# Attention values as the stationary operand, reciprocal sums turned instead of contexts, and a new order of the pairs

**Trace summary.** One profiled execution on the slowest core, in us unless ns is written; L12 is line 12 of the kernel. 1 busy time (PEld: TensorE's weight loads), 2 busy tenths in 40 slices (PEclk: granted clock), 3 DMA queues, 4 the chain that ended last, 5 costly groups with the idle time before them and its releaser, 6 DMA issues.

```text
span 2097.2 us, 49684 instructions
## 1 busy us (share of the span) xinstructions
PE 1845.0 (88%) x14389; PEld 1619.5 (77%) x14390; DVE 1257.5 (60%) x4522; ACT 885.6 (42%) x2903; POOL 716.4 (34%) x774
## 2 busy tenths in 40 slices
PE   4599999999999994878898989999997888888888
PEld 2266899999997773558887888899995777777777
DVE  4534444444455545767777776666663666666667
ACT  2212344444442223225555555555552444444444
POOL 0155000000008863036565655300004555455552
PEclk9789999999999997759999999999997999999999
DMA  9611011111101102101111111366661111111110
GB/s 348 266 36 39 23 35 38 37 35 35 35 28 31 31 18 92 67 25 43 65 42 64 41 64 38 99 200 196 196 199 48 39 41 39 33 40 40 39 40 25
DMA packets 154508, 149.34 MB, mean 71 GB/s; under 512 B 17043, under 2 KB 134486, under 8 KB 154198
## 3 DMA queue, kind: packets, MB, share of 16 engines
q1 hardware_dynamic: 131828, 100.99, 14.9%
q0 software_dynamic: 21760, 46.18, 7.5%
q10 hardware_dynamic: 866, 1.52, 0.2%
HBM read 70.95 MB, written 77.66 MB: 71 GB/s over the span
## 4 chain that ended last, share of the span: by engine, by line
PE 62%; DVE 15%; issue 9%; another core or an unknown queue 6%; ACT 5%; DVEq 1%; DMA 1%; ACTq 0%; SPq 0%; POOL 0%; POOLq 0%
PE ps_y L833 7%; PE ps_y L891 4%; PE ps_up L882 4%; PE ps_t L1040 4%; PE ps_up L1117 4%; PE ps_t L1134 3%; PE ps_up L1016 3%; PE ps_y L1029 3%; PE ps_rec L846 3%; PE ps_rec L848 3%; PE ps_t L851 3%; ACT probs L720 3%; PE ps_t L849 3%; DVE negmax L1614 2%
## 5 line engine op out<-in xcount | busy, mean ns | idle before, releaser
L720 ACT ACTIVATE probs<-ps_up,negmax 128x256 f32<-128x256 f32 x512 | 242.2, 489 | 431.7 <-DVE negmax L1614 324.5
L548 POOL DMA_INDIRECT rows_g<-ys_dram,slot x256 | 248.2, 970 | 475.5 <-DMA ys_dram<-slots_y 242.6
L536 POOL DMA_INDIRECT xs_dram<-xn_tok,slot x256 | 251.6, 983 | 271.0 <-DVE slot L1502 95.5
L1040 PE MATMUL ps_t<-v_sb,probsT 128*128 128x64 f32 x2048 | 274.5, 278 | 12.4 <-DVE ctx_sb L1597 8.2
L1040 PEld LDWEIGHTS ps_t<-v_sb,probsT 128*128 128x128 f32 x2048 | 256.0, 196 | 24.9 <-issue 17.4
L1614 DVE TENSOR_REDUCE negmax<-ps_up 128x2 f32<-128x512 f32 x256 | 164.9, 686 | 140.4 <-remote 88.7
L1029 PE MATMUL ps_y<-misc,probs 128*128 128x128 f32 x1024 | 173.2, 294 | 72.3 <-ACT probs L720 71.9
L833 PE MATMUL ps_y<-zeros 128*128 128x512 bf16 x752 | 222.4, 385 | 0.0
L1380 DVE SCALAR_TENSOR_TENSOR mixn<-ps_rec,cols_sb,th_r 128x16 f32<-128x16 f32 x256 | 59.9, 234 | 258.6 <-ACT th_r L606 119.9
L1029 PEld LDWEIGHTS ps_y<-misc,probs 128*128 128x128 f32 x1024 | 114.2, 146 | 109.1 <-ACT probs L720 90.4
L1016 PE MATMUL ps_up<-kT,qT 64*128 64x256 f32 x1536 | 134.4, 310 | 39.4 <-DVE kT L1570 24.7
(11 more groups left out here) (245 smaller groups left out, 4475.7 us busy)
## 6 DMA issues: line engine op xcount, KB each, us to landing
xs_dram<-zeros SPq DMA_DIRECT2D x52, 512.0 KB, 5.4
xn_tok<-xs_dram SPq DMA_DIRECT2D x88, 256.0 KB, 2.8
ys_dram<-slots_y SPq DMA_DIRECT2D x84, 256.0 KB, 2.4
slots_x<-xs_dram SPq DMA_DIRECT2D x41, 128.0 KB, 2.1
ys_dram<-slots_y SPq DMA_DIRECT2D x40, 128.0 KB, 1.8
gate<-w_gate SPq DMA_DIRECT2D x1, 5120.0 KB, 19.6
down<-w_down SPq DMA_DIRECT2D x8, 640.0 KB
w_sb<-w POOLq DMA_DIRECT2D x16, 256.0 KB, 4.6
```

The lines of the kernel that those rows point to most:

```text
L536: nc.gpsimd.indirect_dma_start(xs_dram, bass.IndirectOffsetOnAxis(ap=slot[:, n, k:k + 1], axis=0), xn_tok[:, n, :], None).then_inc(scatter ...
L548: nc.gpsimd.indirect_dma_start(rows_g[:, i % 16, :], None, ys_dram, bass.IndirectOffsetOnAxis(ap=slot[:, i // TOPK1, i % TOPK1:i % TOPK1 + ...
L720: nc.scalar.activation(probs[:, a, i, :], ps_s[a][:, T * i:T * i + T], ACT.Exp, bias=negmax[:, a, i:i + 1], accum_out=sums[:, j % 4, i, a: ...
L1040: last = nc.tensor.matmul(ps_ctx[:, P * i + HD * a:P * i + HD * a + HD], probsT[:, a, kc, P * i:P * i + P], v_sb[:, j % 2, kc, HD * a:HD * ...
```

**Timings so far.**

| what | value |
|---|---|
| time, median of 3 | 2103.23 us (2101.32 to 2103.77) |
| profiled execution, its own time | 2099.03 us |
| span of its trace | 2097.2 us |
| TensorE busy | 1845.0 us (88%) |
| VectorE busy | 1257.5 us (60%) |
| ScalarE busy | 885.6 us (42%) |
| GpSimd busy | 716.4 us (34%) |
| granted TensorE clock | 0.946 of full |

**Computes.**

```python
q, k, v = proj(wq, bq), proj(wk, bk), proj(wv, bv)      # (16, 16 heads, 256, 64)
scores = jnp.einsum('bhqd,bhkd->bhqk', q, k) * scale
attn = jax.nn.softmax(scores, axis=-1)
ctx = jnp.einsum('bhqk,bhkd->bhqd', attn, v)
ctx = ctx.transpose(0, 2, 1, 3).reshape(b, s, HEADS * HEAD_DIM)
return jnp.einsum('bsd,hd->bsh', ctx, wo) + bo
```

**Change tried.**

- Value products: instead of the turned probabilities as stationary operand (128 columns) and 64 columns of values streamed, the 64 columns of values are stationary and the 256 columns of turned probabilities are streamed. Head 0 goes to partitions 0 to 63 of the result, head 1 to 64 to 127: the context comes out turned already.
- The context's turn and its copy to SBUF go. Instead the reciprocal sums, spread over 64 columns for each head, are turned on TensorE and copied by ScalarE, and VectorE multiplies by the turned tile into `ctxT`.
- ScalarE copies the turned probabilities of both heads; VectorE copied one of them before.
- Queries and keys are made two pairs ahead, after the turn of the first head's probabilities; the order of the calls changes on TensorE, ScalarE and VectorE.
- VectorE's side work comes two rows at a time, in two places of a pair.
- GpSimd waits before every second gather for the next turned head, where it waited before every fourth.

```diff
-                    if i % 4 == 2:
-                        pool.wait_ge(tr_done, 2 * (HB * PAIRS + (i - 16) // 4) + 1)
+                    if i % 2 == 0:
+                        pool.wait_ge(tr_done, 2 * HB * PAIRS + (i - 16) // 2)
...
     def attend(b, x, first):      # ScalarE
         for j in range(PAIRS):
             p = b * PAIRS + j
-            for a in range(2):
-                ... exps of head a
-                if a == 0:
-                    probs_out(h - 1, ...); copy_inputs; ctx_out(p - 2, ...)
-                    qk_out(p + 1, (j + 1) % PAIRS, x, ...)
+            early = first and j == 0
+            qk_out(p + 1, (j + 1) % PAIRS, x, not early)
...
+            if not early:
+                rsums_out(p - 1, not (first and j == 1))
+                probs_out(p - 1, 1, not (first and j == 1))
+            exps(p, j, 0, not early)
+            exps(p, j, 1, not early)
+            probs_out(p, 0, not early)
...
+            def turn_rsums(p, last_v):      # TensorE
+                pe.wait_ge(recip_done, p + 1)
+                pe.wait_ge(v_ready, last_v)
+                for i in range(2):
+                    last = nc.tensor.transpose(ps_v[:, T + P * i:T + P * i + P],
+                                               rsums[:, i, :, :].rearrange("p a d -> p (a d)"), ident)
+                last.then_inc(rsums_turned, 1)
...
-                for i in range(2):
-                    for kc in range(2):
-                        last = nc.tensor.matmul(ps_ctx[:, P * i + HD * a:P * i + HD * a + HD],
-                                                probsT[:, a, kc, P * i:P * i + P],
-                                                v_sb[:, j % 2, kc, HD * a:HD * a + HD],
+                for kc in range(2):
+                    for a in range(2):
+                        last = nc.tensor.matmul(ps_ctx[HD * a:HD * a + HD, 0:T],
+                                                v_sb[:, j % 2, kc, HD * a:HD * a + HD], probsT[:, a, kc, :],
                                                 start=(kc == 0), stop=(kc == 1))
...
                     both_scores(j)
-                    for a in range(2):
-                        turn_probs(h - 1, ...); values(h - 2, ...)
-                        a == 0: turn_ctx(p - 2, ...); qk_mm(..., p + 1, x)
-                        a == 1: v_mm_(..., p + 1, x, ...); project(p - 2, ...)
+                    if not early:
+                        turn_rsums(p - 1, p + 1 + x)
+                        turn_probs(p * 2 - 1, p - 1, 1, not (first and j == 1))
+                    if not (first and j < 2):
+                        project(p - 2, (j - 2) % PAIRS, None if first else b)
+                    if not early:
+                        pe.wait_ge(rsumsT_ready, p)
+                    v_mm_(b + (j + 1) // PAIRS, (j + 1) % PAIRS, p + 1, x)
+                    if not early:
+                        values(p - 1, (j - 1) % PAIRS, x, not (first and j == 1))
+                    turn_probs(p * 2, p, 0, not early)
+                    qk_mm(b + (j + 2) // PAIRS, (j + 2) % PAIRS, p + 2, x)
...
+            def invert_sums(p, j):      # VectorE
+                dve.wait_ge(exp_done, p * 4 + 4)
+                V.reciprocal(rsums[:, :, :, :].rearrange("p i a d -> p (i a) d"),
+                             sums[:, j % 4, :, :].rearrange("p i a -> p (i a)").unsqueeze(2).to_broadcast([P, 4, HD])).then_inc(recip_done, 1)
+
+            def normalise(p):
+                dve.wait_ge(pv_done, p + 1)
+                dve.wait_ge(rsumsT_ready, p + 1)
+                V.tensor_tensor(ctxT[:, :], ps_ctx[:, 0:T], rsumsT[:, :], ALU.mult).then_inc(normed, 1)
...
-                    for k in range(4): side work; probs_out(p * 2, ...)
                     qk_low(p + 1, (j + 1) % PAIRS, x)
...
+                    side_work(b, j, x, (0, 1))
+                    if not early:
+                        normalise(p - 1)
+                    values_out(p + 1, (j + 1) % PAIRS, x, not early)
+                    invert_sums(p, j)
+                    side_work(b, j, x, (2, 3))
```

More of the change, by code:

```diff
@@ L204, in build @@
         sums = sb("sums", [P, 4, 2, 2])
-        rsums = sb("rsums", [P, 2, 2])
-        ctx_sb = sb("ctx_sb", [P, 2, P])
+        rsums = top8[:, :, :].rearrange("p n k -> p (n k)").rearrange("p (i a d) -> p i a d", i=2, a=2)
+        rsumsT = sb("rsumsT", [P, T])
         ctxT = sb("ctxT", [P, 2 * P])
@@ L321, in build @@
         normed = sem("normed")
-        ctxt_done = sem("ctxt_done")
-        ctxT_ready = sem("ctxT_ready")
+        rsums_turned = sem("rsums_turned")
+        rsumsT_ready = sem("rsumsT_ready")
         out_done = sem("out_done")
@@ L680, in qk_out @@
             def qk_out(p, j, x, waits):
-                act.wait_ge(q_mm, p + 1 + x)
+                act.wait_ge(q_mm, p + 1 + 2 * x)
                 if waits:
@@ L687, in qk_out, with probs_out @@
                     .then_inc(qk_high, 1)
-            def probs_out(h, waits):
-                act.wait_ge(tr_done, h + 1)
+            def probs_out(p, a, waits):
+                act.wait_ge(tr_done, p * 2 + a + 1)
                 if waits:
[L693 to L702, removed]
+                    act.wait_ge(pv_done, p)
+                nc.scalar.copy(probsT[:, a, :, :].rearrange("p c t -> p (c t)"), ps_y[:, a, :]) \
+                    .then_inc(pt_copied[a], 1)
             def gate_y1(m):
@@ L709, in gate_y1, with rsums_out, exps @@
                                      ACT.Tanh, scale=0.5).then_inc(y1_silu, 1)
+            def rsums_out(p, waits):
+                act.wait_ge(rsums_turned, p + 1)
+                if waits:
+                    act.wait_ge(normed, p)
+                nc.scalar.copy(rsumsT[:, :], ps_v[:, T:2 * T]).then_inc(rsumsT_ready, 1)
+            def exps(p, j, a, waits):
+                act.wait_ge(max_ready, p * 2 + a + 1)
+                if waits:
+                    act.wait_ge(tr_done, p * 2 + a - 1)
+                for i in range(2):
+                    nc.scalar.activation(probs[:, a, i, :], ps_s[a][:, T * i:T * i + T], ACT.Exp,
+                                         bias=negmax[:, a, i:i + 1],
+                                         accum_out=sums[:, j % 4, i, a:a + 1]).then_inc(exp_done, 1)
             def attend(b, x, first):
@@ L713, in attend @@
                     p = b * PAIRS + j
-                    for a in range(2):
[L715 to L718, removed]
-                        for i in range(2):
-                            nc.scalar.activation(probs[:, a, i, :], ps_s[a][:, T * i:T * i + T], ACT.Exp,
-                                                 bias=negmax[:, a, i:i + 1],
-                                                 accum_out=sums[:, j % 4, i, a:a + 1]).then_inc(exp_done, 1)
-                        if a == 0:
[L724 to L734, removed]
+                    early = first and j == 0
+                    qk_out(p + 1, (j + 1) % PAIRS, x, not early)
+                    if j == PAIRS - 2:
+                        inputs_high(b + 1, x)
+                    if j == PAIRS - 1:
+                        copy_inputs(b + 1, x)
+                    if not early:
[4 more added lines that the diff above has]
+                    probs_out(p, 0, not early)
+                    if j == 2 and x and not first:
+                        gate_y1(b - HB)
             def xT_out(it, h):
@@ L745, in attend_half @@
                 if x:
-                    act.wait_ge(q_mm, b0 * PAIRS + 1 + x)
+                    act.wait_ge(q_mm, b0 * PAIRS + 1 + 2 * x)
                     nc.scalar.copy(xb[:, :], xnT[:, T * b0:T * b0 + T]).then_inc(xb_ready, 1)
@@ L753, in attend_half @@
                     attend(b, x, False)
-                probs_out((b0 + HB) * HEADS - 1, True)
-                ctx_out((b0 + HB) * PAIRS - 2, True)
+                rsums_out((b0 + HB) * PAIRS - 1, True)
+                probs_out((b0 + HB) * PAIRS - 1, 1, True)
                 if x == 0:
@@ L758, in attend_half @@
                     nc.scalar.activation(ln_std[:, 0:1], ln_std[:, 0:1], ACT.Silu)
-                ctx_out((b0 + HB) * PAIRS - 1, True)
             attend_half(0, 0)
@@ L998, in qk_mm, with v_mm_ @@
                 last.then_inc(q_mm, 1)
-            def v_mm_(b, j, p, x, ctx_before):
+            def v_mm_(b, j, p, x):
                 pe.wait_ge(xb_ready, b + 1 + x)
@@ L1003, in v_mm_ @@
                     pe.wait_ge(v_ready, p + x)
-                if ctx_before:
-                    pe.wait_ge(ctxT_ready, p - 2)
                 for i in range(2):
@@ L1031, in turn_probs, with values, project @@
                 last.then_inc(tr_done, 1)
-            def values(h, p, j, a, x, waits):
-                pe.wait_ge(pt_copied[a], p + 1)
-                pe.wait_ge(v_ready, p + 1 + x)
-                if a == 0 and waits:
-                    pe.wait_ge(normed, p)
-                for i in range(2):
-                    for kc in range(2):
```

(52 more changed lines are left out.)

**After the run.** Run time went down by 2.4%.

The changed kernel took 2050.86 us (median of 8 runs, 2044.98 to 2056.33) against 2101.26 us for the kernel before (8 runs, 2098.27 to 2104.74) on the same chip: a ratio of 0.9761, 95% interval 0.9746 to 0.9777, 50 us faster. The forecast was 1980 us.

The account below looks back on a forecast made before the run. The prediction took TensorE's own work to bound the first attention stage and late maxima behind gathers to slow the second; -65 us and -60 us made -125 us from 2103, so 1980 us, range 1925 to 2060 us.

Parts of the forecast that it names:

- the forecast 125 us: Whole kernel: 65 us less in the first attention stage and 60 us less in the second, from 2103 to 1980 us.
- TensorE bounds the first stage with its own work, 6.45 us a pair: First attention stage: TensorE, busy 90%, bounds the pair; 6.45 falls to about 5.4 us, 64 pairs, -65 us.
- The 10% of idle time: First attention stage: TensorE's idle share of a pair, expected to shrink with queries and keys made a pair earlier.
- Value products from 1.85 us to 1.0 to 1.2 us: Each pair's value products: eight of 256 columns, 1.8 us in turn or 0.9 overlapped; partial overlap taken, 1.0 to 1.2 us.
- VectorE keeps about 4.8 us a pair: Attention pairs: VectorE's work stays at about 4.8 us a pair after the change.
- Second stage from 7.54 to 6.6 us because the gathers come two and two and the queue before the maximum shortens: Second attention stage, per pair: split gathers and a shorter queue before VectorE's maximum give -60 us.
- the 1.64 us before the maximum: Second attention stage: VectorE's maximum starts 1.64 us late behind something remote, about 0.9 us after the last of four gathers.
- A floor of 5.0 us from four transfers on GpSimd: Attention pairs: four scatters or gathers at 1.26 us each need 5.0 us on GpSimd, a floor for the pair.

**Why the time came out at 2051 us and not at 1980 us.**

Of the forecast 125 us, 51 us came in the profiled executions. 54 of the missing 74 us are the first attention stage's (11 us gained, not 65), 13 us the second's (47 us, not 60), 7 us lie outside both. The main cause of the miss is that TensorE's own work did not bound the first stage. A pair took about 6.45 us there, and with nearly all scatters left out the same instructions took 5.63 us. The rest is the scatters' effect: TensorE's signals come late beside them, and with eight value products for a pair instead of sixteen the stage still took 407.5 us, for 418.1 us before.

While GpSimd works on an indirect scatter or gather, the signals by which TensorE tells the other engines that its products are ready come late. In the second attention stage of the kernel before, the signal for the scores came 1.75 us late on average, VectorE's maximum stood idle behind it, ScalarE's exponentials behind that, and TensorE's next turn behind them: with 16 gathers in place of 256 that stage took 360.5 us instead of 470.5 us, and the signal's delay was 0.16 us. Why GpSimd's transfers hold TensorE's signals, and not the other engines', is not shown.

The main cause of the gain is that the changed kernel suffers less from this in the second stage. Counted by stages with nearly all scatters and gathers left out (those runs were on another chip), the transfers cost the kernel before 418.1 - 355.0 = 63 us and 470.5 - 363.4 = 107 us, and the changed one 407.5 - 349.6 = 58 us and 423.5 - 379.9 = 44 us. That is 69 us less. The engines' own work, in contrast, became longer: 355.0 + 363.4 = 718 us before, 349.6 + 379.9 = 730 us after. The balance is 58 us over both stages; 51 us are left in the span, as what lies outside the stages took 7 us more in that execution.

What in the change makes the second stage less sensitive was not isolated. Two readings fit the traces, and both can hold. One: the gathers come mostly in twos instead of fours, because VectorE now adds its rows two at a time in two places of a pair. The scores' signal was 1.98 us late beside a burst of four before, and after it 0.71 us beside a burst of two and 1.31 us beside one of four; in the first stage, where the scatters come in twos both before and after, the cost hardly changed (63 and 58 us). Two: VectorE, with its 1.74 us reciprocal and side rows ahead of the maximum, is mostly still busy while a signal is late, so the maximum waited 24 us in all instead of 140 us. The run that inverted the four sums first and spread them by a copy fits both: its gathers ran together more (29 bursts of four for 22), the signal was 1.36 us late for 0.81 us, VectorE waited more, and its second stage took 447.7 us for 423.5 us. But more of its pairs met the lower level of TensorE's clock (27 for 11 of 63), so how much each gives stays open.

Point by point:

- **TensorE bounds the first stage with its own work, 6.45 us a pair.** This step failed. The engine was busy 90% by modelled ends, but with the transfers left out the same instructions need 5.63 us a pair. The other 0.8 to 1.0 us went with the transfers, which hold TensorE's signals (0.77 us on average for the scores in that stage, 0.17 us without them), and a shorter TensorE could not remove it: the first stage gained 11 us, not 65. The 10% of idle time that the earlier queries and keys were to shrink did not shrink: TensorE was busy 90% before and 81% after.
- **Value products from 1.85 us to 1.0 to 1.2 us.** Right: 1.02 us. The two heads' products, in two column halves, run side by side: two start 0.04 us apart and the next two 0.22 us after them, so 256 columns take 0.13 us each over the eight, where one after the other at the rate of the 128-column projection would be 0.22 us. The page "TensorE: Matmul & The Clock Gate" of the Trainium skill, in its part on packing small matmuls, says that products in distinct column groups run at the same time; the trace agrees, by those 0.13 us.
- **VectorE keeps about 4.8 us a pair.** Wrong, by a term that the forecast put at nothing: the wider reciprocal. It grew from 4 columns (0.17 us) to 256 (1.74 us), 223 us over the kernel, and without the transfers, where VectorE bounds the first stage, a pair took 5.55 us. With the transfers left out VectorE was busy without a gap in the first stage and 95% in the second, and the changed kernel was slower than before (1962 us for 1943 us). With the reciprocal of four sums and a copy it was 1853 us. "VectorE: DVE Perf Modes" of the Trainium skill, in "First, the fixed hardware budget", describes the reciprocal as an iterated division; the 6.8 ns a column of this trace, against 1.15 ns (294 ns for 256 columns) of the copy that replaces it, agree.
- **That reciprocal as the explanation of the small gain.** It was the first explanation after the result, and fell: with it shortened the kernel took 2067 us, 0.9806 of before, where the change has 0.9761. Its cost showed only in the runs where no signal is late.
- **Second stage from 7.54 to 6.6 us because the gathers come two and two and the queue before the maximum shortens.** Nearly the right size (6.67 us a pair, 47 us for the 60 forecast), and both things did happen: mostly twos for fours, and 24 us of waits before the maximum for 140 us over the kernel. It was right to read the 1.64 us before the maximum as the thing to gain, and that it ended 0.9 us after a gather. What splits the gathers is VectorE's side rows in two places, not GpSimd's changed wait: that wait alone, in the kernel before, left them in fours and gave 0.9993 (0.9972 to 1.0013); taken back out of the change, it left them in twos and gave 0.9767. That the twos are the cause of the gain was not shown by a run of its own.
- **A floor of 5.0 us from four transfers on GpSimd.** Not reached by any kernel with its transfers (the shortest stage is 407.5 / 63 = 6.5 us a pair); their price was not GpSimd's own time but what happens to TensorE's signals beside them.

**What to carry to other kernels.**

When one engine's waits end at odd times by "remote" although its producer's products are long over, compare the producer's end with the semaphore's update and look for indirect transfers beside it; leaving the transfers out for one run gives the price of a stage at once. Busy shares of TensorE, by modelled ends, hide part of such gaps: the stage that read 90% busy took 418 us, and the same instructions 355 us without the transfers. Price a VectorE instruction by operation times width. Inverting the few values first and spreading them by a copy is shorter here (0.17 + 0.29 us for 1.74 us), but whether it pays is a question of what else bounds the stage: here it paid only without the transfers. And when one edit is tried alone to test a cause, look in its trace whether the thing that it was to change did change: GpSimd's wait was moved in two runs, and the gathers came as before in both.

**What the runs showed of the hardware that was not expected.**

- TensorE's semaphore updates for the scores came up to 3.2 us late beside GpSimd's indirect transfers (mean 1.75 us in the second stage before), up to 6.0 us in the run with the short reciprocal, and 0.17 us on average, at most 0.31 us, with nearly all transfers left out. TensorE itself went on starting products meanwhile.
- They were later beside a burst of four gathers (1.98 us before, 1.31 us after) than beside one of two (0.71 us after).
- 240 gathers of 64 KB each, spread over 64 pairs, cost 110 us of a 470 us stage at a mean DMA share of 0.14.
- A spread reciprocal of 128 x 256 values takes 1743 ns, one of 128 x 4 takes 168 ns, a spread copy of 128 x 256 takes 294 ns.
- The same shortening of VectorE's work was worth -109 us without the transfers (one run each) and +16 us with them (by the ratios to the kernel before, +10 us).
